# Row-sum reciprocals of three groups of four spread through DRAM, and one convolution tap issued later

### Which function is being tuned?

```python
def _L0_conv_ref(x, sin, cos, mask, wq, bq, wk, bk, wv, bv, lepe_w, lepe_b, wo, bo):
    q = x @ wq.T + bq
    k = (x @ wk.T + bk) * scaling
    v = x @ wv.T + bv
    lepe = conv_general_dilated(v, lepe_w, 5x5, feature_group_count=C) + lepe_b
    ...
    qr = theta_shift(qh, sin, cos).reshape(B, NH, H * W, -1)
    kr = theta_shift(kh, sin, cos).reshape(B, NH, H * W, -1)
    qk = jnp.einsum('bnld,bnmd->bnlm', qr, kr) + mask
    attn = jax.nn.softmax(qk, axis=-1)
    out = jnp.einsum('bnlm,bnmd->bnld', attn, vr)
    out = jnp.swapaxes(out, 1, 2).reshape(B, H, W, -1) + lepe
    return out @ wo.T + bo
...
x = x + _L0_conv_ref(_gn(x), ...)   # x: 8 x 32 x 32 x 768 fp32, 12 heads of 64, group norm over 32 groups
```

### Which lines change?

For groups 0 to 2 of each step the matmuls with the identity and ScalarE's copy are left out. VectorE writes the reciprocals into the first four columns of a 128x32 tile and transposes it in blocks of 32. SyncE writes four pieces of four rows of 32 into a DRAM tensor of 4 x 128 (`r_scr`), waits until they have landed, and reads them back with two transfers, each broadcast over 64 partitions, into `inv_sb`. VectorE multiplies the product with `inv_sb`. Group 3 is done as before. One tap of VectorE moves from slot 16, ahead of the multiplication of group 2, to slot 17, behind it. The dynamic DMA scratch is set from 1024 to 128.

```diff
@@ -354,7 +355,10 @@
         mask_sb = sb("mask_sb", [P, NMASK, L], fp32)
         neg_max = sb("neg_max", [P, NQ], fp32)
         rowsum = sb("rowsum", [P, NQ], fp32)
-        rowrec = sb("rowrec", [P, NQ], fp32)
+        rowrec = sb("rowrec", [P, NG], fp32)
+        rec_in = sb("rec_in", [P, TURN], fp32)
+        rec_turned = sb("rec_turned", [P, TURN], fp32)
+        inv_sb = sb("inv_sb", [P, GQ], fp32)
         prob = sb("prob", [P, NPROB, L], fp32)
         p_turned = sb("p_turned", [P, 2, 2, NK, GQ], fp32)
 
...
@@ -464,6 +472,21 @@
             def residual(b, a):
                 sp.dma_start(x_res[:, a % 2, :], xt[b, :, a // 2, a % 2 * HALF:(a % 2 + 1) * HALF]).then_inc(s_xr[a % 2], 16)
 
+            def inverse_rows(t, g):
+                sp.wait_ge(s_turned, t * (NG - 1) + (g + 1))
+                sp.sem_inc(s_gate, 1)
+                sp.wait_ge(s_att, t * NG + g + FREE)
+                for a in range(P // TURN):
+                    sp.dma_start(r_scr[:, a * TURN:(a + 1) * TURN],
+                                 rec_turned[a * TURN:a * TURN + NG, :]).then_inc(s_rscr, 16)
+
+            def inverse_spread(t, g):
+                sp.wait_ge(s_rscr, (t * (NG - 1) + (g + 1)) * 16 * (P // TURN) + FREE)
+                for h in range(2):
+                    sp.dma_start(inv_sb[h * HD:(h + 1) * HD, :].rearrange("c (u p) -> c u p", p=P),
+                                 r_scr.rearrange("(u h) p -> h u p", h=2)[h].unsqueeze(0).to_broadcast([HD, 2, P])
+                                 ).then_inc(s_spread, 16)
+
             def weights_kq(p, j):
                 sp.wait_ge(s_proj, p * 6 + 4)
                 sp.dma_start(w_sb[:, 0:2], w_scr[j, :, 0:2]).then_inc(s_wkq, 16)
...
@@ -481,6 +504,10 @@
 
                     sp.wait_ge(s_min, t * NQ + max(i - NMASK + 1, 0) + FREE)
                     sp.dma_start(mask_sb[:, i % NMASK, :], mask[j * 2 + i % 2, i // 2]).then_inc(s_mask[i % NMASK], 16)
+                    if i in (7, 11, 15):
+                        inverse_rows(t, (i - 7) // 4)
+                    if i in (8, 12):
+                        inverse_spread(t, (i - 8) // 4)
                     if first and i in (4, 5):
                         sp.wait_ge(s_proj, t * 6 + 6)
                         g.load(sp, xt, b + 1, i - 4, 1 - par)
...
@@ -500,10 +527,13 @@
                     if i == (11 if last else 10):
                         swap(t + 1, 1)
                         weights_kq(t + 1, j + 2)
+                inverse_spread(t, NG - 2)
                 if last:
+                    sp.sem_inc(s_gate, 1)
                     sp.wait_ge(g.xlo_ok, (b + 2) * NT)
                     residual(b, 0)
                     residual(b, 1)
+                sp.sem_inc(s_gate, 1)
                 sp.wait_ge(s_s, t * NQ + NQ)
                 for h in range(2):
                     stack_k(t + 1, h)
...
@@ -618,11 +649,10 @@
                     nc.scalar.activation(p_turned[:, i // NG % 2, i % 2, :, i // 2 % 2 * P:(i // 2 % 2 + 1) * P],
                                          pt[:].rearrange("p a (k q) -> p (a k) q", q=P), ACT.Copy).then_inc(s_ev, 1)
 
-                def inverse_out(g):
-                    act.wait_ge(s_pv, t * NG + (g + 1) + FREE)
-                    if g == 0:
-                        act.wait_ge(s_otlo, t + FREE)
-                    nc.scalar.activation(attended_of(j)[:, g * GQ:(g + 1) * GQ], pv[:, 1, :], ACT.Copy).then_inc(s_inv, 1)
+                def inverse_out():
+                    act.wait_ge(s_pv, t * NG + NG + FREE)
+                    act.wait_ge(s_otlo, t + FREE)
+                    nc.scalar.activation(attended_of(j)[:, (NG - 1) * GQ:NG * GQ], pv[:, 1, :], ACT.Copy).then_inc(s_inv, 1)
 
                 def tap_products(k):
                     r, c = k // KS, k % KS
...
@@ -643,8 +673,8 @@
                 ends = group_ends(SHARE_LAST if last else SHARE)
                 own_biases(t + 1, jn)
                 for i in range(NQ + 5):
-                    if i in INVERSE_AT:
-                        inverse_out(INVERSE_AT[i])
+                    if INVERSE_AT.get(i) == NG - 1:
+                        inverse_out()
                     if LAG <= i < NQ + LAG:
                         turned_out(i - LAG)
                     if i < NQ:
...
@@ -775,17 +805,18 @@
                             pe.wait_ge(shared.aff_ok, b + 2)
                     for k in range(k_first, k_stop):
                         for h in range(2):
-                            nc.tensor.matmul(pv[h * HD:(h + 1) * HD, 0, :], v_nat[:, k, h, :],
+                            mm = nc.tensor.matmul(pv[h * HD:(h + 1) * HD, 0, :], v_nat[:, k, h, :],
                                              p_turned[:, g % 2, h, k, :], start=(k == 0), stop=(k == NK - 1))
                     if k_stop < NK:
                         return
-                    pe.wait_ge(s_rec, t * NG + (g + 1))
-                    for u in range(2):
-                        for h in range(2):
-                            at = NG * g + 2 * u + h
-                            mm = nc.tensor.matmul(pv[h * HD:(h + 1) * HD, 1, u * P:(u + 1) * P],
-                                                  rowrec[:, at:at + 1].to_broadcast([P, HD]), ident[:],
-                                                  start=True, stop=True)
+                    if g == NG - 1:
+                        pe.wait_ge(s_rec, t + 1)
+                        for u in range(2):
+                            for h in range(2):
+                                at = 2 * u + h
+                                mm = nc.tensor.matmul(pv[h * HD:(h + 1) * HD, 1, u * P:(u + 1) * P],
+                                                      rowrec[:, at:at + 1].to_broadcast([P, HD]), ident[:],
+                                                      start=True, stop=True)
                     mm.then_inc(s_pv, 1)
 
                 share = SHARE_LAST if last else SHARE
...
@@ -843,15 +874,16 @@
 
         @block.vector
         def _(dve):
-            for free in (s_min, s_res, s_pv, s_t, s_ev, s_ota, s_att, s_exp, s_othi, s_otlo, s_add, *s_store):
+            for free in (s_min, s_res, s_pv, s_t, s_ev, s_ota, s_att, s_exp, s_othi, s_otlo, s_add, s_rscr, *s_store):
                 dve.sem_inc(free, FREE)
             dve.sem_inc(s_oev, FREE_OEV)
             nc.vector.memset(v_pad[:], 0.0).then_inc(s_ready, 1)
+            nc.vector.memset(rec_in[:], 1.0).then_inc(s_ready, 1)
             dve.wait_ge(s_const, 16 * (NCONST + 1))
             nc.vector.tensor_scalar(pbias[:, :, 0], cols[:, :, COL_K], HD ** -0.5, None, ALU.mult).then_inc(s_ready, 1)
             nc.vector.tensor_copy(pbias[:, :, 1:3], cols[:, :, COL_Q:COL_V + 1]).then_inc(s_ready, 1)
             nc.vector.tensor_scalar(sin_sb[:], sin_sb[:], sign[:, 0:1], None, ALU.mult).then_inc(s_ready, 1)
-            dve.wait_ge(s_ready, 4)
+            dve.wait_ge(s_ready, 5)
 
             def rotate_cos(p, n):
                 dve.wait_ge(s_swap[n], p * 32 + 32)
...
@@ -907,12 +939,25 @@
 
                 def inverse(g):
                     dve.wait_ge(s_exp, t * NQ + NG * (g + 1) + FREE)
-                    nc.vector.reciprocal(rowrec[:, NG * g:NG * g + NG], rowsum[:, NG * g:NG * g + NG]).then_inc(s_rec, 1)
+                    sums = rowsum[:, NG * g:NG * g + NG]
+                    if g == NG - 1:
+                        dve.wait_ge(s_pv, t * NG + FREE)
+                        nc.vector.reciprocal(rowrec[:], sums).then_inc(s_rec, 1)
+                        return
+                    n = t * (NG - 1) + (g + 1)
+                    dve.wait_ge(s_rscr, (t * (NG - 1) + g) * 16 * (P // TURN) + FREE)
+                    nc.vector.reciprocal(rec_in[:, 0:NG], sums).then_inc(s_recin, 1)
+                    dve.wait_ge(s_recin, n)
+                    nc.vector.transpose(rec_turned[:], rec_in[:]).then_inc(s_turned, 1)
 
                 def attended(g):
-                    dve.wait_ge(s_inv, t * NG + (g + 1))
-                    nc.vector.tensor_tensor(attended_of(j)[:, g * GQ:(g + 1) * GQ], pv[:, 0, :],
-                                            attended_of(j)[:, g * GQ:(g + 1) * GQ], ALU.mult).then_inc(s_att, 1)
+                    own = attended_of(j)[:, g * GQ:(g + 1) * GQ]
+                    if g == NG - 1:
+                        dve.wait_ge(s_inv, t + 1)
+                    else:
+                        dve.wait_ge(s_pv, t * NG + (g + 1) + FREE)
+                        dve.wait_ge(s_spread, (t * (NG - 1) + (g + 1)) * 32)
+                    nc.vector.tensor_tensor(own, pv[:, 0, :], own if g == NG - 1 else inv_sb[:], ALU.mult).then_inc(s_att, 1)
 
                 def output_sum(p, k):
 
...
@@ -950,9 +995,9 @@
                     if i == 1 and not first:
                         output_sum(t - 1, j - 1)
                     if last:
-                        taps({2: 1, 3: 1, 4: 1, 5: 1, 6: 1, 9: 1, 11: 1, 14: 1, 16: 2, 17: 1}.get(i, 0))
```

(24 more changed lines are left out.)

### Where does the old version spend its time?

The page is one execution under the profiler, slowest core; times in us unless marked ns, Lnnn a source line. Parts: engine busy times, 40 slices in busy tenths (PEclk is TensorE's granted clock), DMA queues, the critical chain, the costliest instruction groups (busy, mean ns, idle before and its releaser), DMA issues.

```text
span 4005.2 us, 74026 instructions
## 1 busy us (share of the span) xinstructions
PE 3837.4 (96%) x24560; PEld 2230.3 (56%) x24560; DVE 3121.1 (78%) x3300; ACT 2950.1 (74%) x3943; POOL 2320.7 (58%) x868
## 2 busy tenths in 40 slices
PE   3999999999999999999999999999999999999999
PEld 1555555555555555555545555556555565555555
DVE  4798858989489894988849888588965889669885
ACT  3787858878487884878748887578866887678884
POOL 1566636667266672657726576366754666456663
PEclk9999999999999999999999999999999999999999
DMA  7655545555555455555555554555545555465554
GB/s 279 208 170 164 169 151 205 172 169 167 167 185 171 163 175 175 173 178 168 160 183 163 179 167 144 202 178 175 162 144 197 174 173 158 148 213 172 170 164 134
DMA packets 222360, 698.10 MB, mean 174 GB/s; under 512 B 30400, under 2 KB 30656, under 8 KB 217792
## 3 DMA queue, kind: packets, MB, share of 16 engines
q1 hardware_dynamic: 208192, 668.67, 51.3%
q10 hardware_dynamic: 13824, 25.17, 1.6%
HBM read 530.67 MB, written 34.60 MB: 141 GB/s over the span
## 4 chain that ended last, share of the span: by engine, by line
PE 76%; issue 9%; DVE 6%; ACT 4%; DMA 1%; SPq 1%; POOL 0%; DVEq 0%; ACTq 0%; POOLq 0%
PE pj L719 24%; PE pv L778 15%; PE ps L758 14%; PE pt L766 13%; PE ps L823 8%; DVE dw L903 3%; DVE ps L937 2%; PE pv L786 2%; ACT prob L653 1%; ACT p_turned L618 1%; PE ps L731 1%; ACT tap L634 1%; PE pv L169 1%; DMA out_t<-out_sb 1%; ACT kq L583 0%
## 5 line engine op out<-in xcount | busy, mean ns | idle before, releaser
L563 POOL TENSOR_TENSOR dw_all<-dw_all,tap 128x1024 f32<-128x1024 f32 x576 | 1588.6, 2758 | 692.7 <-ACT tap L634 675.4
L719 PE MATMUL pj<-x,w_sb 128*128 128x512 f16 x5292 | 1281.7, 381 | 54.7 <-DMA w_sb<-w_scr 40.7
L937 DVE CUSTOM_DVE_ANT_0 ps<-ps,mask_sb 128x1024 f32<-128x1024 f32 x768 | 940.6, 1225 | 414.0 <-PE ps L758 268.7
L903 DVE SCALAR_TENSOR_TENSOR dw<-v_pad,dw_cols,dw 128x1024 f32<-128x1024 f32 x480 | 1060.1, 2208 | 3.1
L653 ACT ACTIVATE prob<-ps,neg_max 128x1024 f32<-128x1024 f32 x768 | 856.5, 1115 | 212.0 <-DVE neg_max L937 204.6
L618 ACT ACTIVATE p_turned<-pt 128x1024 f32<-128x1024 f32 x768 | 786.9, 1025 | 218.8 <-PE pt L766 216.4
L778 PE MATMUL pv<-p_turned,v_nat 128*64 128x256 f32 x6144 | 783.8, 393 | 64.1 <-DVE o_split L914 50.2
L719 PEld LDWEIGHTS pj<-x,w_sb 128*128 128x128 f16 x5292 | 487.1, 98 | 636.9 <-issue 150.8
L766 PEld LDWEIGHTS pt<-ident,prob 128*128 128x128 f32 x6144 | 712.7, 141 | 174.3 <-issue 52.6
L766 PE MATMUL pt<-ident,prob 128*128 128x128 f32 x6144 | 801.3, 273 | 6.2 <-ACT p_turned L618 5.9
L634 ACT ACTIVATE tap<-v_pad,dw_cols 128x1024 f32<-128x1024 f32 x672 | 788.4, 1173 | 2.0 <-POOL dw_all L563 2.0
(11 more groups left out here) (79 smaller groups left out, 2630.8 us busy)
## 6 DMA issues: line engine op xcount, KB each, us to landing
mask_sb<-mask_in SPq DMA_DIRECT2D x768, 512.0 KB, 3.5
kq_swap<-kq SPq DMA_DIRECT2D x196, 256.0 KB, 2.4
w_sb<-w_scr SPq DMA_DIRECT2D x50, 768.0 KB, 4.5
x<-xt_in SPq DMA_DIRECT2D x18, 1536.0 KB, 9.7
k_hihi<-kq_swap SPq DMA_DIRECT2D x196, 128.0 KB, 2.3
k_lolo<-kq_swap SPq DMA_DIRECT2D x196, 128.0 KB, 2.4
q_stack<-kq_swap SPq DMA_DIRECT2D x196, 128.0 KB, 2.3
x_res<-xt_in SPq DMA_DIRECT2D x96, 256.0 KB, 2.9
```

Of the source, the lines that this page charges most:

```text
L563: nc.gpsimd.tensor_tensor(dw_all[:], tap[:, 0] if k == 1 else dw_all[:], dw[:] if k == DW_AT else tap[:, n % 2], ALU.add).then_inc(s_add, 1)
L719: mm = nc.tensor.matmul(pj[:], w_sb[:, n, k, s, :], g.xn[buf][:, k, m, h * HALF:(h + 1) * HALF], start=(y == 0), stop=(y == PER - 1))
L903: ins = nc.vector.scalar_tensor_tensor(image, src, dw_cols[:, w:w + 1], image, ALU.mult, ALU.add)
L937: nc.vector.tensor_tensor_reduce(out=ps[:, i % 2].rearrange("p a n -> p (a n)"), in0=ps[:, i % 2].rearrange("p a n -> p (a n)"), in1=mask_ ...
```

### What were the times without the change?

| | us |
|---|---|
| median of three runs | 4006.2 (4005.69 to 4007.36) |
| profiled execution | 4007.02, span 4005.2 |
| granted TensorE clock | 0.994 |
| TensorE matmul busy | 3837.4 (96%) |
| VectorE busy | 3121.1 (78%) |
| ScalarE busy | 2950.1 (74%) |
| GpSimd busy | 2320.7 (58%) |
| product of probabilities and values, L778, idle before it | 64.1 |
| mask tile, issue to landing (median) | 3.5 |
| stack copy `k_hihi`, issue to landing (median) | 2.3 |

### What was expected?

The prediction took TensorE to bound the kernel: 4006 us less 63 for the removed matmuls, less 10 for shorter waits, plus 5 for steps where SyncE's queue doesn't fit, gave 3938 us, with a range of 3905 to 3972 us.

### What happened to the run time?

Faster: a run takes 0.65% less time than it did.

The changed kernel takes 3981.6 us (median of 4 runs, 3977.77 to 3983.83) against 4006.8 us before, a ratio of 0.9935 with a 95% interval of 0.9918 to 0.9952. It is 25 us faster, where 68 were forecast.

The account below looks back on a forecast made before the run.

Parts of the forecast that it names:

- TensorE is busy for 96% and makes 76% of the chain, so 144 x 0.44 = 63 us lie all on the path: TensorE: leaving out three of four groups' identity matmuls in each of 48 steps saves 63 us, all on the path.
- VectorE is busy for only 78%: VectorE: gets a small transpose and a wait on itself in three slots, but is busy for only 78%; no time booked.
- A moved tap and a shorter wait give 10 us: Products with the values: VectorE's multiplication no longer waits for ScalarE's copy or, in group 2, slot 16's second tap; 10 us gained.
- SyncE's queue just fits, 5 us for where it doesn't: SyncE: stack copies pushed back some 1.5 us still land in time; 5 us taken back for steps where they don't.
- late stack copies: SyncE: if small pieces land in 4.5 us, not 2.3, about 4063 us; slower by over 0.2% had chance 0.09.

Follow-up runs that it names:

- the kernel without any spreading: Changed kernel without the transpose and the transfers to or from DRAM, groups 0 to 2 multiplied with ones: 3999.6 us, ratio to the kernel before 0.9983.

### Why was the prediction wrong?

**The main cause.** The change frees TensorE of 63 us of work, but TensorE has to wait for VectorE at several places in a step, and VectorE is late there because of GpSimd's additions: its operations stretch while GpSimd works. So 30 of the 63 us came back as idle time of TensorE, 168 us before and 198 us after, and its busy time fell by 53 us and not by 63. With 13 of GpSimd's 14 additions of a step cut to a sixteenth of their width in both kernels, the same change brings 58.7 us (3919.4 to 3860.7 us), TensorE is 93% of the chain and its idle time stays, 106 and 110 us; with them whole it brings 25 us (4006.8 to 3981.6 us). That GpSimd's additions take the gain is shown by this; how much of it goes by the stretched operations and how much by GpSimd's part of the rotation, which VectorE waits for and which stands in GpSimd's queue behind its additions, is not.

**"TensorE is busy for 96% and makes 76% of the chain, so 144 x 0.44 = 63 us lie all on the path": this was the step that failed. The size was right, the path was not.** From the first matmul of a group's last part to the next work behind the group is 1453 ns before and 1017 ns after, 0.436 us, times 144 is 62.8 us. But only the second and third of an image's six steps gain, by 1.8 us each and 29 us in all, counted from VectorE's first mask addition of a step to that of the next; the other four together gain nothing. At the end of the fifth step VectorE works without a gap for 17.84 us before and 18.00 us after, and TensorE waits 2.8 us in it both times. In the first step TensorE now waits 1.16 us in the middle, for a multiplication that stands behind VectorE's rotation sum, which takes 3.30 us beside GpSimd; before the change TensorE came too late to wait. Removing the same work with nothing put in its place, the tap moved in both kernels, brought 35 us (4035.0 to 3999.6 us), and 19 us more of idle time on TensorE. The 96% averaged over steps of unlike kinds. It also counts TensorE as busy where it only runs slower: a product takes 5.36 us instead of 3.67 after such a wait.

**"VectorE is busy for only 78%": this was the reading that let that step pass, and it was wrong.** The number was read as room. Of 480 taps of one shape some take 1.28 us, some 3.4 and many something between, and their mean is 2.2. It is 1.44 with GpSimd's additions cut, and VectorE's share of the span is then 63%. After the change, at the end of the fifth step of one image, two taps together take 6.86 us, from 1905.37 on; GpSimd's additions run from 1905.34 to 1907.70 and from 1908.80 to 1911.15. Had each tap waited for the addition before it and then run for 1.1 to 1.3 us, they would take what they took. The Trainium skill says on its page "SBUF — State Buffer", section "Who interferes with whom", that a VectorE instruction with two inputs in SBUF and a GpSimd instruction that reads SBUF exclude each other, the later one being blocked until the earlier one is done. The trace agrees, in both orders: a split that began 0.16 us before an addition took 1.22 us and the addition 3.27 instead of 2.36, and the next split, begun inside the addition, took 3.39. So do the taps of the whole span: 307 of the 309 that begin inside one of GpSimd's convolution additions end 1.08 to 1.09 us after its end. The addition of the mask, with one input in PSUM, keeps its 1.20 to 1.27 us whether GpSimd runs or not; that too fits the page's condition.

**"A moved tap and a shorter wait give 10 us": wrong as a sum of parts.** The wait of the product's matmuls for VectorE's multiplication was 50.2 us and is 54.5 us with the change. Moved alone, the tap did shorten it, to 16.5 us, and the kernel took 30 us longer (4035.0 us). In the changed kernel the moved tap is worth 43 us: with it put back the kernel takes 4024.5 us, more than before the change. What a tap costs depends on whether it meets GpSimd, 1.3 or 3.4 us, and every part of the change shifts that. So does the transpose, which the prediction booked as a small cost: added alone to the kernel without any spreading it brought 15 us (3999.6 to 3984.4 us), while VectorE's taps fell from 1101 to 995 us. That this is the reason there is read from the trace and not tried.

**"SyncE's queue just fits, 5 us for where it doesn't": right that it fits, and the 5 us weren't needed.** With the transfers alone the kernel took the time that it takes without any spreading (3997.2 against 3999.6 us). VectorE did wait longer for masks, 143 us after the change against 92 before, but not because of the transfers: without any of them it waited 147 us. An issue of a small piece takes 0.28 us and not the 0.61 that was assumed. The way to a slower kernel that the prediction named, late stack copies, didn't happen: TensorE waited for a stack copy once in the span, for 5.8 us, both before and after.

**What stays open.** How the 38 us between 63 and 25 divide over the places in a step wasn't measured apart. Nor was what GpSimd does to VectorE told apart from what it does to its own queue. The smaller DMA scratch wasn't tried by itself either; all the kernels made from the changed one have it.

### What carries over to other kernels?

Before counting a saving on the busiest engine, split the trace by kinds of step and look in each for a place where the busiest engine waits, or nearly waits, for another one that is late; what is saved ahead of that place comes back there as waiting. Compare the busiest engine's idle time before and after: it tells how much of a saving came back, wherever a step is said to begin. Compare the durations of one instruction of one shape: when they spread from 1.28 to 3.4 us, the engine's busy share holds waiting, and 78% busy may be the limit. Where two engines get in each other's way like this, parts of a change don't add (30 us lost alone, 43 us gained in company), so each is to be timed with the rest in place and again without it.

### What did the runs show of the hardware that was not expected?

VectorE's taps and splits, with two inputs in SBUF, take 1.21 to 1.28 us alone and up to 3.4 us when they begin inside a GpSimd addition of the same size, ending 1.08 to 1.09 us after it; when they begin first, the addition grows from 2.36 to up to 3.4 us. The mask's addition, with one input in PSUM, didn't change: in the changed kernel it took 1.22 to 1.27 us in all 768 cases, 484 of them beside such an addition.

TensorE's clock falls in short waits inside a kernel that is 95% busy. After a wait of 6.15 us the granted clock was 0.59 over the next 5.90 us, and the product took 6.01 us instead of 3.67. After waits of 2.8 us it fell in some images and not in others: the product of the fifth step took 5.2 to 5.4 us in five of eight images of the changed kernel and 3.67 in three. With the tap moved alone the wait there was 0.33 us and the product took 3.67 us in all eight. The Trainium skill's page "TensorE: Matmul & The Clock Gate", section "What's actually happening", names the two levels, 1.2 and 2.4 GHz. The rows agree in that the granted clock stands at 1.00 in undisturbed stretches; the 0.59 is a stretch that has both levels in it.

A transfer that broadcasts 64 KB from DRAM landed in 2.8 us (median of 288), four pieces of four rows of 128 bytes could be read back 1.9 us after the last was issued in the step shown above, and 18 such transfers more in each step made no difference that can be measured.
